# One core, gated attention and a routed FFN: where the first loads queue, and the order of side work on four engines

## The chip, the core and the metric

The kernel runs on one core of a Trainium2 chip. The metric is the device time of one execution in microseconds (us), lower is better; the time of before is the median of three runs. The engines are TensorE (PE in the profile; PEld is its weight load), VectorE (DVE), ScalarE (ACT), GpSimd (POOL) and SyncE (SP), whose queue issues most of the DMAs. Each engine executes its own instructions in order and waits on semaphores where the program says so.

## What is computed

The reference, cut to what matters, with the dequantization of the 4-bit weights written as `dequant`:

```
x = x + tanh(g_xattn) * (0.6 * sigmoid(si[:, :, None] + sj[:, None, :] + b)   # si = ctx . W[:D], sj = ctx . W[D:]
                         + 0.4 * layernorm(x))                                # x is (4, 512, 512), ctx (4, 512, 128)
h = layernorm(x).reshape(2048, 512)
probs = softmax(h @ gate_w.T)                     # 16 experts
vals, idx = top_k(probs, 4);  w = vals / sum(vals)
act_e = silu(h @ Wg_e) * (h @ Wu_e)               # Wg, Wu = dequant(gate_up_packed, gate_up_scales), 512 x 384 each
out = sum over the 4 experts of w * (act_e @ dequant(down_packed, down_scales))
out = out + swiglu(h @ shared_gate_up) @ shared_down
x = x + tanh(g_ffn) * out
```

## The kernel before

The 2,048 tokens are 16 tiles of 128 (`NT`), four to each batch (`TB`). Every product of the FFN is made of three matmuls over high and low fp16 halves, so each tile's activations are split into halves too. The order on each engine is written out by hand.

**Head.** SP issues the four loads of quantization scales (`ld_sc`), then the context and x of batches 0 and 1 (`load_ctx`, `load_x`); ACT issues six small loads (`ld_const`: the two attention vectors `wij`, the bias, the two gates, the router's weights). DVE splits the scales in five steps (L713 to L717), then waits for `ld_const` and makes `wj_all` (L721). PE, per batch, transposes the context (`transpose_ctx`, L1156) and makes the scores (`score_parts`, L1165 and L1168), four batches in a row; ACT copies the transposes (`copy_ctxT`) and takes the sigmoids (`scores`, L573). DVE measures x (`first_stats`: L729, L731, L732), POOL makes the inverse deviations (`inverse_std`, L438) and the first normalization (`scaled_x`, four instructions of L444 per batch), DVE adds the attention (`attend`, L759) and measures again (`second_stats`). POOL's `norm_factors` (L451, L452, L454) then serve ACT's `high_x` (L581, L585) and POOL's `low_x` (L461), after which PE can transpose the tile (`transpose_x`, L1192) and score it for the router (L1198). Meanwhile DVE dequantizes the shared expert (`take_words` L949, `dequant`): the gate and up part until the tick L988, the down part after it.

**Shared expert.** For each tile i of 16, PE runs half of gate and up (L1208), the transposes of the previous tile's activations (L1222), the other half, and the previous tile's down product (L1236). ACT follows with `gate` (L619) and `high_halves` (L626), and DVE with `activations` (L995), `low_halves` (L1000) and `add_y` (L1004). At fixed tiles DVE has side work on top, in `after_shared_slot`: the normalization of batches 2 and 3 at i = 2 to 4, the dequantization of expert 0 (`first_weights`, four parts) at i = 5 to 8, routing at i = 9 and 10, `token_weights` (L794 to L799) at i = 11, `mark` (L1029, L1031) at i = 11 and 12, whose products PE sums into the token lists (`list_tokens`, L1263) after POOL's L495, `lists` at i = 13, tables at i = 14.

**Routed experts.** The tokens go through 72 slots of 128 rows sorted by expert. POOL gathers a slot's rows (`gather`: copy L513, a tiny operation L505, the DMA L516), and adds the result to the output (`add`: copy of indices L524, L505, the DMA L534, with `added`, `yev_done` and `st_out` as its waits). A gather reads what SP stored: the rows (`st_rows`) and the weights (`st_cw`, stored after DVE's `cw_ready`). SP loads the next expert's words and scales (`load_expert`) in the same order as its stores, so the load of expert 1 stands behind the store of the weights. DVE dequantizes the next expert between the slots; PE's slots of an expert wait for its tick L954.

## Time and profile before

| | us |
|---|---|
| runs (median; lowest to highest) | 689.59; 688.93 to 690.56 |
| the profiled execution: its time | 689.59 |
| its span | 687.8 |
| PE busy in the span | 622.2 |
| DVE busy | 495.9 |
| ACT busy | 325.5 |
| POOL busy | 339.1 |

The profiled execution took as long as the median run; 1.79 us of it lie outside the span. A timeline row gives the start, the busy time, the engine, the line and operation, what is written from what, the count, and in brackets the idle time just before it with what ended that idle time. A row with a count stands for that many instructions in a row. Idle time counts only on an engine that others wait for.

### The profile page before, as it was taken

To read this page: it belongs to the slowest core of one execution; us is meant where nothing else is said; L and a number is where in the kernel's file an instruction comes from. 1 tells how busy PE (TensorE), PEld (TensorE's weight loads), DVE (VectorE), ACT (ScalarE), POOL (GpSimd) and SP (SyncE) were. 2 spreads that over 40 slices of the span, in tenths; PEclk is the share of its full clock that TensorE was granted. 3 is DMA by queue.
4 is the path that set the end of the run, shared out by engine and by line. 5 is a ranking of instruction groups with operands and counts; after the bars stand their busy time and mean duration, and the time that the engine had idled before them with its cause. 6 is when DMAs were issued, how large, how long until landed. Compare 5 with 4: busy or idle time off the path is not lost.

```text
span 687.8 us, 17262 instructions
## 1 busy us (share of the span) xinstructions
PE 622.2 (90%) x4394; PEld 376.7 (55%) x4395; DVE 495.9 (72%) x1271; ACT 325.5 (47%) x558; POOL 339.1 (49%) x510
## 2 busy tenths in 40 slices
PE   3768869877898999999999999999999999999992
PEld 2444546445555566565655656565665656566561
DVE  6978788989676758687788767688588878767110
ACT  1763667331343454554445455454555544454541
POOL 2631844115234465555546555564655646565432
PEclk9999989998999999999999999999999999999997
DMA  8670111119156876758587684948767587644532
GB/s 233 220 228 2 62 46 63 48 41 286 51 156 146 201 172 141 170 126 184 111 210 164 143 210 82 227 74 202 175 136 175 118 202 160 148 89 78 91 38 41
DMA packets 49841, 93.72 MB, mean 136 GB/s; under 512 B 8840, under 2 KB 16776, under 8 KB 49816
## 3 DMA queue, kind: packets, MB, share of 16 engines
q0 software_dynamic: 16128, 38.35, 30.0%
q1 hardware_dynamic: 32936, 55.04, 27.4%
q8 instruction: 11, 0.18, 0.1%
q10 hardware_dynamic: 752, 0.04, 0.1%
q14 instruction: 14, 0.11, 0.1%
HBM read 65.16 MB, written 28.24 MB: 136 GB/s over the span
## 4 chain that ended last, share of the span: by engine, by line
PE 74%; DVE 10%; ACT 4%; DMA 4%; POOL 3%; issue 2%; SPq 1%; DVEq 0%; POOLq 0%; ACTq 0%
PE gu_ps L1208 43%; PE bank L1236 20%; PE bank L1248 4%; PE bank L1222 4%; DMA dn_sc<-dn_scale_halves 2%; DMA room_a<-in_ctx 1%; PE gu_ps L1168 1%; DVE act L995 1%; POOL mix_room L495 1%; ACT acth L626 1%; DVE X L1004 1%; DVE acth L1000 1%; PE bank L1165 1%; POOL room_a L461 1%; ACT mix_room L585 1%
## 5 line engine op out<-in xcount | busy, mean ns | idle before, releaser
L1208 PE MATMUL gu_ps<-wgu,mix_room 128*128 x1728 | 305.1, 326 | 3.4 <-DVE tick L954 2.1
L1208 PEld LDWEIGHTS gu_ps<-wgu,mix_room 128*128 128x128 f16 x1728 | 166.2, 98 | 115.1 <-issue 8.0
L1236 PE MATMUL bank<-wdn,aT 128*128 (+1 forms) x792 | 185.3, 379 | 4.2 <-ACT aT L633 3.7
L534 POOL DMA_INDIRECT out<-mix_room,idx_s x72 | 122.7, 1705 | 32.0 <-issue 30.9
L633 ACT ACTIVATE aT<-bank 128x768 f16<-128x768 f16 x88 | 71.2, 810 | 136.9 <-PE bank L1222 132.1
L1236 PEld LDWEIGHTS bank<-wdn,aT 128*128 128x128 f16 x792 | 77.3, 98 | 88.9 <-issue 2.2
L505 POOL TENSOR_TENSOR pool_tick<-ones 128x1 f32<-128x1 f32 x144 | 35.8, 249 | 163.4 <-DMA out<-mix_room,idx_s 86.4
L995 DVE SCALAR_TENSOR_TENSOR act<-gu_ps,wslot,sg x72 | 44.5, 617 | 96.4 <-ACT sg L619 84.4
L626 ACT ACTIVATE acth<-act 128x384 f16<-128x384 f32 x88 | 46.0, 523 | 128.2 <-DVE act L995 128.2
L516 POOL DMA_INDIRECT room_b<-token_rows,idx_g x72 | 76.9, 1067 | 12.2 <-issue 3.7
L1000 DVE TENSOR_TENSOR acth<-act,acth (+1 forms) x88 | 51.1, 580 | 38.2 <-ACT acth L626 37.8
L931 DVE TENSOR_TENSOR wgu<-dq_code,gu_sc 128x768 f16<-128x768 f16 x136 | 73.5, 582 | 2.3
L644 ACT ACTIVATE mix_room<-bank 128x1024 f16<-128x1024 f16 x72 | 73.2, 1017 | 0.0
L1208 PE MATMUL gu_ps<-wgu,xT 128*128 128x384 f16 x384 | 71.3, 339 | 0.0
L619 ACT ACTIVATE sg<-gu_ps 128x384 f32<-128x384 f32 x88 | 43.2, 491 | 59.0 <-PE gu_ps L1208 59.0
L1222 PE MATMUL bank<-id,acth 128*128 128x128 f16 x528 | 44.2, 220 | 9.5 <-ACT acth L626 7.4
L1208 PEld LDWEIGHTS gu_ps<-wgu,xT 128*128 128x128 f16 x384 | 37.5, 101 | 25.5 <-issue 5.0
L513 POOL COPY idx_g<-room_b 128x1 int32 (+1 forms) x72 | 39.3, 546 | 23.3 <-PE bank L1248 11.8
L1222 PEld LDWEIGHTS bank<-id,acth 128*128 128x128 f16 x528 | 36.3, 98 | 23.5 <-ACT acth L626 11.8
L1248 PE MATMUL bank<-id,room_b 128*128 128x128 f16 x576 | 44.4, 220 | 0.0
L937 DVE TENSOR_TENSOR wdn<-dn_code,dn_sc 128x384 f16<-128x384 f16 x136 | 43.5, 361 | 0.7
L650 ACT ACTIVATE mix_room<-bank 128x512 f32<-128x512 f32 x72 | 41.8, 580 | 3.0 <-PE bank L1236 3.0
(157 smaller groups left out, 594.6 us busy)
## 6 DMA issues: line engine op xcount, KB each, us to landing
dn_sc<-dn_scale_halves SPq DMA_DIRECT2D x34, 384.0 KB
dn_raw<-in_L_ffn_down_packed SPq DMA_DIRECT2D x48, 256.0 KB
gu_sc<-gu_scale_halves SPq DMA_DIRECT2D x34, 192.0 KB
X<-in_x SPq DMA_DIRECT2D x4, 1024.0 KB, 8.1
token_rows<-room_a SPq DMA_DIRECT2D x16, 256.0 KB, 2.0
out<-X SPq DMA_DIRECT2D x4, 1024.0 KB, 11.6
gu_raw<-in_L_ffn_gate_up_packed SPq DMA_DIRECT2D x16, 192.0 KB
gu_raw<-in_L_ffn_gate_up_packed SPq DMA_DIRECT2D x16, 191.9 KB
```

What stands on the lines that cost most here:

```text
L516: nc.gpsimd.indirect_dma_start(xg[:, b, :], None, rows_dram[:, :], bass.IndirectOffsetOnAxis(idx_g[:, b:b + 1], 0)).then_inc(xg_ld[b], 16)
L534: nc.gpsimd.indirect_dma_start(out[:, :], bass.IndirectOffsetOnAxis(idx_s[:, b:b + 1], 0), y_sb[:, b, :], None, compute_op=ALU.add).then_i ...
L626: nc.scalar.activation(acth[:, b, 0, :], act[:, b, :], ACT.Copy).then_inc(ah_done, 1)
L633: nc.scalar.activation(aT[:, b].rearrange("p a c t -> p (a c t)"), at_ps, ACT.Copy).then_inc(aT_done, 1)
L644: nc.scalar.activation(xTs[:, b, :], xT_ps, ACT.Copy).then_inc(xTs_done, 1)
L931: link(nc.vector.tensor_tensor(wgu[:, buf, hl, c, :], dq_code[:, :], gu_sc[:, buf, hl, :], ALU.mult), wait=False)
L995: nc.vector.scalar_tensor_tensor(act[:, b, :], gu_ps[:, 2 + b, 0:I], weight, sg[:, b, :], ALU.mult, ALU.mult).then_inc(act_done, 1)
L1000: nc.vector.tensor_tensor(acth[:, b, 1, :], act[:, b, :], acth[:, b, 0, :], ALU.subtract).then_inc(al_done, 1)
L1208: mm = nc.tensor.matmul(ps[b][:, 0:I], x(xp * HC + c), wgu[:, w, wp, c, col:col + I], start=(c == 0 and xp == 0 and wp == 0), stop=(c == H ...
L1222: mm = nc.tensor.transpose(at_ps[:, k * P:(k + 1) * P], acth[:, b, hl, t * P:(t + 1) * P], id16[:, :])
L1236: mm = nc.tensor.matmul(y_ps[0 if shared else b][:, :], aT[:, b, ap, t, :], wdn[:, w, wp, t, :], start=(n == 0), stop=(n == 3 * IC - 1))
L1248: mm = nc.tensor.transpose(xT_ps[:, k * P:(k + 1) * P], chunk_h(halves[:, k // HC, :], k % HC), id16[:, :])
```

## The change

Six edits, on five engines:

- The loads of the context and of x of batches 0 and 1 move from SP's queue to ACT's, in the order context 0, context 1, x 0, contexts 2 and 3, then a wait for the scales, then x 1. The six small loads move from ACT's queue to SP's, behind the scales.
- POOL: `scaled_x(1)` moves behind `norm_factors(0)`, and `scaled_x(3)` behind `norm_factors(2)`. On DVE, `x_factors(3)` moves behind `second_stats(2)` to match.
- ACT: the first two tiles' `gate` both stand ahead of both `high_halves`.
- DVE: `attend(3)` and `second_stats(3)` go from i = 4 to i = 5, the first part of expert 0's dequantization from i = 5 to i = 4.
- DVE: `token_weights` goes from i = 11 to i = 13, ahead of `lists`.
- POOL's `add`: the wait for the slot's result comes first and the copy of the indices last, the last add waits for all earlier ones, and the tables count the padding slot to the last expert, in place of a minimum.

```diff
@@ block.sync
-            load_ctx(0)
-            load_x(0)
-            for b in range(1, B):
-                load_ctx(b)
-            load_x(1)
+            for k in range(2):
+                sp.dma_start(wij[:, k:k + 1], xattn_w.rearrange("o (k p) -> k p o", p=P)[k],
+                             allow_slow_non_contiguous=True).then_inc(ld_const, 16)
+            sp.dma_start(bias[:, :], xattn_b.unsqueeze(0).broadcast_to([P, 1])).then_inc(ld_const, 16)
+            sp.dma_start(gates[:, 0:1], g_xattn.unsqueeze(0).broadcast_to([P, 1])).then_inc(ld_const, 16)
+            sp.dma_start(gates[:, 1:2], g_ffn.unsqueeze(0).broadcast_to([P, 1])).then_inc(ld_const, 16)
+            sp.dma_start(gws[:, :], gate_w).then_inc(ld_const, 16)
@@ block.gpsimd
             inverse_std(0, 1)
-            scaled_x(1)
             inverse_std(1, 0)
             norm_factors(0)
+            scaled_x(1)
             low_halves_x(0)
...
             scaled_x(2)
-            scaled_x(3)
             inverse_std(1, 2)
             norm_factors(2)
+            scaled_x(3)
             low_halves_x(2)
...
-            def add(s, b):
-
-                pool.wait_ge(st_out, 16 * (B + 1))
+            def add(s, b, all_before=False):
+
+                pool.wait_ge(yev_done, s + 1)
                 if not isinstance(s, int) or s >= 2:
                     pool.wait_ge(added[b], 8 * (s - b))
-                nc.gpsimd.tensor_copy(idx_s[:, b:b + 1], tok[:, bass.ds(s, 1)]).then_inc(idx_s_ready, 1)
-                pool.wait_ge(idx_s_ready, s + 1)
...
-                pool.wait_ge(yev_done, s + 1)
+                if all_before:
+                    pool.wait_ge(added[1 - b], 8 * (s + b))
+                pool.wait_ge(st_out, 16 * (B + 1))
+                nc.gpsimd.tensor_copy(idx_s[:, b:b + 1], tok[:, bass.ds(s, 1)]).then_inc(idx_s_ready, 1)
+                pool.wait_ge(idx_s_ready, s + 1)
                 hold_wait()
@@ block.scalar
+            load_ctx(0)
+            load_ctx(1)
+            load_x(0)
+            load_ctx(2)
+            load_ctx(3)
+            a.wait_ge(ld_sc, 64)
+            load_x(1)
             a.wait_ge(ld_const, 16 * 6)
...
             for i in range(2):
-                activate(i, i)
+                gate(i, i)
+            for i in range(2):
+                high_halves(i, i)
             copy_aT(0, 0)
@@ block.vector
-                step(nc.vector.tensor_tensor(odd_f[:, :], cum_f[:, E - 1:E], odd_f[:, :], ALU.add))
-                step(nc.vector.tensor_scalar(pairs_i[:, :], odd_f[:, :], 0.5, -2.0, ALU.mult, ALU.add), wait=False)
+                step(nc.vector.tensor_tensor(cum_f[:, E - 1:E], cum_f[:, E - 1:E], odd_f[:, :], ALU.add))
+                step(nc.vector.tensor_scalar(pairs_i[:, :], cum_f[:, E - 1:E], 0.5, -2.0, ALU.mult, ALU.add), wait=False)
...
-                    step(nc.vector.tensor_scalar(slot_i[:, :], slot_f[:, :], float(E - 1), None, ALU.min), wait=False)
+                    step(nc.vector.tensor_copy(slot_i[:, :], slot_f[:, :]), wait=False)
...
                 if i == 3:
                     x_factors(2)
-                    x_factors(3)
                     attend(2)
                     second_stats(2)
+                    x_factors(3)
                 if i == 4:
+                    first_weights(0)
+                if i == 5:
                     attend(3)
                     second_stats(3)
-                if i == 5:
-                    first_weights(0)
...
-                if i == 11:
-                    token_weights()
...
                 if i == 13:
+                    token_weights()
                     lists()
```

Three places in the order of instructions show what moved. On ACT, where the shared expert begins, before (`xT` are the copied transposes of x, `sg` is the gate, `acth` the high half, `aT` the copied transposes of the activations):

```order
L590 ACTIVATE xT<-bank 128x1024 x2
L619 ACT_TABLE_LOAD
L619 ACTIVATE sg<-gu_ps 128x384
L626 ACTIVATE acth<-act 128x384
L619 ACTIVATE sg<-gu_ps 128x384
L626 ACTIVATE acth<-act 128x384
L633 ACTIVATE aT<-bank 128x768 x2
```

and of the change:

```order
L593 ACTIVATE xT<-bank 128x1024 x2
L622 ACT_TABLE_LOAD
L622 ACTIVATE sg<-gu_ps 128x384 x2
L629 ACTIVATE acth<-act 128x384 x2
L636 ACTIVATE aT<-bank 128x768 x2
```

The second tile's gate now stands ahead of the first tile's high half.

On POOL, at batches 2 and 3 (`X` is the first normalization, `room_a` the low halves of batch 2), before:

```order
L438 TENSOR_TENSOR rstd<-veps,mhalf 128x4 x2
L444 TENSOR_SCALAR X<-X,lnA,lnB 128x512 x8
L438 TENSOR_TENSOR rstd<-veps,mhalf 128x4
L451 TENSOR_SCALAR xs<-rstd 128x4
L452 TENSOR_SCALAR xm<-rstd 128x4
L454 TENSOR_TENSOR xm<-xm,mv 128x4
L461 TENSOR_TENSOR room_a<-mix_room,room_a 128x512 x4
```

and of the change:

```order
L435 TENSOR_TENSOR rstd<-veps,mhalf 128x4 x2
L441 TENSOR_SCALAR X<-X,lnA,lnB 128x512 x4
L435 TENSOR_TENSOR rstd<-veps,mhalf 128x4
L448 TENSOR_SCALAR xs<-rstd 128x4
L449 TENSOR_SCALAR xm<-rstd 128x4
L451 TENSOR_TENSOR xm<-xm,mv 128x4
L441 TENSOR_SCALAR X<-X,lnA,lnB 128x512 x4
L458 TENSOR_TENSOR room_a<-mix_room,room_a 128x512 x4
```

Four of the eight large instructions now stand directly ahead of the first low half of batch 2. The same holds in the head for batches 0 and 1.

On DVE, i = 4 to the start of i = 6 (L995 to L1004 are a tile's own three steps, L759 to L732 `attend` and `second_stats`, L901 to L931 the first part of the dequantization), before:

```order
L995 SCALAR_TENSOR_TENSOR act<-gu_ps,shared_w,sg 128x384
L1000 TENSOR_TENSOR acth<-act,acth 128x384
L1004 SCALAR_TENSOR_TENSOR X<-bank,X 128x512
L759 SCALAR_TENSOR_TENSOR X<-xT,tg,X 128x512 x4
L729 BN_STATS stats<-X 128x6 x4
L731 BN_AGGR mv<-stats 128x2 x4
L732 TENSOR_SCALAR veps<-mv 128x4
L995 SCALAR_TENSOR_TENSOR act<-gu_ps,shared_w,sg 128x384
L1000 TENSOR_TENSOR acth<-act,acth 128x384
L1004 SCALAR_TENSOR_TENSOR X<-bank,X 128x512
L901 TENSOR_SCALAR dq_sign<-gu_half 128x768
L902 TENSOR_SCALAR dq_mag<-gu_half 128x768
```

and of the change:

```order
L906 TENSOR_SCALAR dq_sign<-gu_half 128x768
L907 TENSOR_SCALAR dq_mag<-gu_half 128x768
L922 TENSOR_TENSOR dq_mag<-dq_mag,dq_sign 128x768
L928 TENSOR_SCALAR dq_code<-dq_mag 128x768
L936 TENSOR_TENSOR wgu<-dq_code,gu_sc 128x768 x2
L1000 SCALAR_TENSOR_TENSOR act<-gu_ps,shared_w,sg 128x384
L1005 TENSOR_TENSOR acth<-act,acth 128x384
L1009 SCALAR_TENSOR_TENSOR X<-bank,X 128x512
L764 SCALAR_TENSOR_TENSOR X<-xT,tg,X 128x512 x4
L734 BN_STATS stats<-X 128x6 x4
L736 BN_AGGR mv<-stats 128x2 x4
L737 TENSOR_SCALAR veps<-mv 128x4
```

The two pieces of side work have changed places around a tile's own steps.

## Rows read from the trace of the kernel before

**Rows 1.** Windows: stretch, length, busy per engine, granted clock, DMA share, GB/s.
```profile
230.00:640.00 410.00, 408.26 (x2882) 245.51 (x2881) 306.47 (x765) 204.25 (x369) 234.71 (x368) 1.00 0.68 152
```

**Rows 2.** Timeline of the head, all engines, columns as told above.
```profile
7.09 0.48 DVE L713 TENSOR_SCALAR wgu<-wgu 128x612 f32<-128x612 f32 x1 [3.84 <-DMA wgu<-in_L_ffn_down_scales]
...
9.54 0.20 ACT L563 ACTIVATE tg<-gates 128x2 f32<-128x2 f32 x1 [4.59 <-DMA mix_room<-in_L_ffn_gate_w]
...
12.49 1.11 PE L1156 MATMUL bank<-id,room_a 128*128 128x128 f32 x4 [2.60 <-DMA room_a<-in_ctx]
...
24.43 3.03 POOL L444 TENSOR_SCALAR X<-X,lnA,lnB 128x512 f32<-128x512 f32 x4 [1.83 <-DVE lnA L752]
...
28.35 0.56 DVE L949 COPY gu_half<-gu_raw 128x768 uint16<-128x768 uint16 x1 [0.76 <-DMA dn_sc<-dn_scale_halves]
...
42.58 0.06 DVE L988 MEMSET tick<- 128x1 f32 x1
...
45.53 9.23 PE L1208 MATMUL gu_ps<-wgu,xT 128*128 128x384 f16 x48
```

**Rows 3.** Timeline: one DVE operation pair, alone and beside POOL's work.
```profile
30.60 1.02 DVE L931 TENSOR_TENSOR wgu<-dq_code,gu_sc 128x768 f16<-128x768 f16 x2
...
36.02 2.83 DVE L931 TENSOR_TENSOR wgu<-dq_code,gu_sc 128x768 f16<-128x768 f16 x2
```

**Rows 4.** Timeline where the shared expert begins, ACT, DVE and PE.
```profile
52.08 0.52 ACT L626 ACTIVATE acth<-act 128x384 f16<-128x384 f32 x1 [0.68 <-DVE act L995]
...
53.11 0.42 DVE L914 TENSOR_SCALAR dn_bits<-dn_raw,dn_shift 128x384 int32<-128x384 int32 x1
...
54.80 0.49 ACT L619 ACTIVATE sg<-gu_ps 128x384 f32<-128x384 f32 x1 [2.20 <-PE gu_ps L1208]
...
58.81 2.10 PE L1236 MATMUL bank<-wdn,aT 128*128 128x512 f16 x9 [1.56 <-ACT aT L633]
```

**Rows 5.** Timeline: PE's first transposes of batch 1.
```profile
70.54 0.64 PE L1192 MATMUL bank<-id,room_a 128*128 128x128 f16 x8 [2.97 <-POOL room_a L461]
```

**Rows 6.** Timeline from i = 4 to i = 6, DVE, POOL and PE.
```profile
87.02 0.62 DVE L995 SCALAR_TENSOR_TENSOR act<-gu_ps,shared_w,sg 128x384 f32<-128x384 f32 x1
...
89.30 3.63 DVE L759 SCALAR_TENSOR_TENSOR X<-xT,tg,X 128x512 f32<-128x512 f32 x4
...
91.15 1.24 POOL L461 TENSOR_TENSOR room_a<-mix_room,room_a 128x512 f16<-128x512 f32 x1 [1.68 <-ACT mix_room L585]
...
92.44 1.04 PE L1192 MATMUL bank<-id,room_a 128*128 128x128 f16 x8 [2.92 <-POOL room_a L461]
...
97.44 0.62 DVE L995 SCALAR_TENSOR_TENSOR act<-gu_ps,shared_w,sg 128x384 f32<-128x384 f32 x1 [1.39 <-ACT sg L619]
...
104.93 0.62 DVE L995 SCALAR_TENSOR_TENSOR act<-gu_ps,shared_w,sg 128x384 f32<-128x384 f32 x1 [0.74 <-ACT sg L619]
```

**Rows 7.** Timeline at i = 11 and 12: token weights, first mark, first list.
```profile
148.21 0.41 DVE L794 TENSOR_TENSOR r_exp<-r_exp,sel 128x256 f32<-128x256 f32 x1
...
150.01 1.49 DVE L1029 TENSOR_TENSOR mix_room<-pos_slot,slot_h 128x1280 f16<-128x1280 f16 x1
...
154.96 1.17 PE L1263 MATMUL bank<-mix_room,room_a 128*128 128x80 f16 x16 [2.78 <-POOL mix_room L495]
```

**Rows 8.** DMA issues: line's tiles, queue, count, KB each, us from issue to landing.
```profile
token_rows<-cw SPq DMA_DIRECT2D x1, 128.0 KB, 3.0
```

**Rows 9.** Timeline from the first gather to the fourth expert's words.
```profile
172.33 0.19 POOL L513 COPY idx_g<-room_b 128x1 int32<-128x1 int32 x1 [2.46 <-DVE tick L865]
...
186.08 2.12 PE L1208 MATMUL gu_ps<-wgu,mix_room 128*128 x12 [2.10 <-DVE tick L954]
...
198.26 2.27 SPq L310 DMA_DIRECT2D gu_raw<-in_L_ffn_gate_up_packed  x2
...
216.74 0.56 DVE L949 COPY gu_half<-gu_raw 128x768 uint16<-128x768 uint16 x1 [4.17 <-DMA dn_sc<-dn_scale_halves]
```

**Rows 10.** Timeline of the end, POOL.
```profile
677.77 0.19 POOL L505 TENSOR_TENSOR pool_tick<-ones 128x1 f32<-128x1 f32 x1 [2.20 <-DMA out<-mix_room,idx_s]
```

More of the change, by code:

```diff
@@ L348, in _ @@
                 sp.dma_start(sc_all[:, columns(k)], spread(ap, k)).then_inc(ld_sc, 16)
-            def load_ctx(b):
-                sp.dma_start(ctxs[:, b * TB:(b + 1) * TB, :], ctx_t[b]).then_inc(ld_ctx[b], 16)
-            def load_x(b):
-                sp.dma_start(X[:, b * TB:(b + 1) * TB, :], x_t[b]).then_inc(ld_x[b], 16)
-            load_ctx(0)
-            load_x(0)
-            for b in range(1, B):
-                load_ctx(b)
-            load_x(1)
+            for k in range(2):
[5 more added lines that the diff above has]
+            sp.dma_start(gws[:, :], gate_w).then_inc(ld_const, 16)
             sp.wait_ge(vs, SPLIT_STEPS)
@@ L371, in _ @@
             for b in range(2, B):
-                load_x(b)
+                sp.dma_start(X[:, b * TB:(b + 1) * TB, :], x_t[b]).then_inc(ld_x[b], 16)
             load_words(sp, gu_packed[0], dn_packed[0], 1)
@@ L547, in _ @@
             for k in range(-4, 0):
-                add(2 * inner + 4 + k, k % 2)
+                add(2 * inner + 4 + k, k % 2, all_before=k == -1)
             for b in range(2):
@@ L553, in _, with load_ctx, load_x @@
         def _(a):
-            for k in range(2):
-                a.dma_start(wij[:, k:k + 1], xattn_w.rearrange("o (k p) -> k p o", p=P)[k],
-                             allow_slow_non_contiguous=True).then_inc(ld_const, 16)
-            a.dma_start(bias[:, :], xattn_b.unsqueeze(0).broadcast_to([P, 1])).then_inc(ld_const, 16)
-            a.dma_start(gates[:, 0:1], g_xattn.unsqueeze(0).broadcast_to([P, 1])).then_inc(ld_const, 16)
-            a.dma_start(gates[:, 1:2], g_ffn.unsqueeze(0).broadcast_to([P, 1])).then_inc(ld_const, 16)
-            a.dma_start(gws[:, :], gate_w).then_inc(ld_const, 16)
+            def load_ctx(b):
+                a.dma_start(ctxs[:, b * TB:(b + 1) * TB, :], ctx_t[b]).then_inc(ld_ctx[b], 16)
+            def load_x(b):
+                a.dma_start(X[:, b * TB:(b + 1) * TB, :], x_t[b]).then_inc(ld_x[b], 16)
+            load_ctx(0)
[5 more added lines that the diff above has]
+            load_x(1)
             a.wait_ge(ld_const, 16 * 6)
```

## The prediction, made before the changed kernel ran

> **What bounds the kernel now.** I read the windows first, then the timeline of everything outside the long steady part, and last the waits of PE. From 230 to 640 us PE is busy 408.26 of 410 us [rows 1]: there nothing on another engine costs time unless it makes PE wait, and no matmul is added or taken away. So the change can act only in the head (0 to 45 us), in the shared expert with its side work (45 to 186), at the first expert boundaries (186 to 217) and in the tail. What the reader is to see in the timeline is who is waited for in each.
>
> In the head PE cannot run its first gate and up product before 45.53; the dequantized weights were ready at 42.58, so DVE had 2.95 us of slack there and the x path (ACT, POOL) set the time [rows 2]. At 58.81, 70.54 and 92.44 PE had sat idle for 1.56, 2.97 and 2.92 us, in each case for the chain DVE, POOL, ACT, and not because of its own work [rows 4 to 6]. From 104.93 on, where DVE had waited only 0.74 us for a gate [rows 6], the timeline shows DVE in steady work up to the marks, and PE's first list waits 2.78 us for the marks' products [rows 7]. So up to about 170 us DVE's queue and POOL's are the clock of this kernel, and every microsecond added to them is paid.
>
> **The change part by part.** The sum is made against the profiled execution, 689.59 us (span 687.8 and 1.79 outside), which is also the median.
>
> *Loads in the head.* SP now issues the scales and six small loads, ACT the large ones. Context 1, for which PE waited until 12.49 behind x 0, comes earlier. But PE's scores also need `wj_all`, which follows the scales (7.09) and DVE's five split steps of about 3.5 us, and the small loads, which landed for ACT at 9.54 and are now queued behind the scales, some 1.9 us later [rows 2]. ACT's tanh waits for them, and its copy of the first context stands behind that. I expect the scores to begin near 12.3 instead of 13.6 (12.49 and 1.11 of transposes). The bounds are 10.9 (the split alone) and 15; PE's chain gains about 1.3. DVE gains nothing, since its first statistics follow `wj_all`: I add 0.6 for scales that share the DMA engines with a megabyte of contexts and x. Its next work is a chain of its own up to 28.35, where the shared expert's words are taken.
>
> *`scaled_x(1)` behind `norm_factors(0)`.* Its four instructions took 3.03 us at 24.43, beside statistics, and slowed nothing [rows 2]. They now run after 31, beside the dequantization. The price of that neighbour is seen at 36.02: a pair that takes 1.02 us alone took 2.83 beside two of POOL's instructions, about 0.9 for each [rows 3]. Four instructions of 0.76 hold DVE between 0 and 3.03 us; I take 2.6, near the upper end, since DVE has no other kind of work there. One more low half than before falls into the stretch (0.9). The tick moves from 42.58 to 42.58 + 0.6 + 2.6 + 0.9 = 46.7, past PE's 45.53: the slack is gone and DVE sets the start, +1.15 (from -2.3, if PE's whole gain counts, to +3). The row shows that the two engines shut each other out. The Trainium skill, SBUF — State Buffer, "SBUF: two separate sides", calls the port that they share an exclusive lock, held for the whole instruction; by that rule the four would cost DVE their full 3.03 and the sum would be 0.4 higher.
>
> *Both gates ahead of both high halves.* Before, the first high half ran at 52.08, while PE made tile 1's product. Now it stands behind tile 1's gate, which could not begin before 54.80 and takes 0.49 [rows 4]: it runs at 55.3, 3.2 us later. DVE's low half waits for it, and queued behind that on DVE stand the last two parts of the down weights (begun at 53.11), the second activation, the tick that PE's down product needs, `attend(1)` and the second statistics. DVE had nothing left to do ahead of it. PE's transposes lose 1.6, but the down product at 58.81 and the x path at 70.54 lose the full 3.2 [rows 4, 5]. In return the second gate would be ready sooner, which nobody waits for. I take +3.2 (2.5 to 3.3).
>
> *`scaled_x(3)` behind `norm_factors(2)`.* Its four instructions now stand directly ahead of the low half of tile 8, which began at 91.15 and for which PE waited until 92.44 [rows 6]. With `x_factors(3)` after the statistics they cannot start before POOL's factors are done, near 89.5, and last 3.0 to 3.8: the low half slips by 1.4 to 2.1, I take 1.8. What leaves the stretch before it, DVE's small factor steps and POOL's products after 83 us, was hidden.
>
> *`attend(3)` and its statistics for the first dequantization.* The activation of i = 5 slips with PE to 97.44 + 1.8 = 99.2. A tile's own steps take 87.02 to 89.30 = 2.28, and attend with statistics 89.30 to 96.05 (97.44 less its 1.39 of wait) = 6.75 [rows 6], of which 0.35 is POOL's nearness; I take 6.4. The activation of i = 6 then runs at 99.2 + 2.3 + 6.4 = 107.9 instead of 104.93. At i = 4 the shorter dequantization only lengthens an idle spell. This and the step above are together +3.0 (2.0 to 4.0), and they are paid in full because DVE's stretch without slack starts there.
>
> *`token_weights` from i = 11 to i = 13.* It leaves 148.21 to 150.01, so the marks come 1.8 us earlier, and PE was waiting for them [rows 7]: -1.8 (-1.0 to -2.2). At i = 13 it stands ahead of the lists, which so stay where they were. But the weights' store now runs last: it takes 3.0 us to land [rows 8], is issued about 1.2 us before the first gather's 172.33, and POOL's first gather waits for it, some 1.8 later [rows 9], while PE arrives 1.8 earlier. The first transposes of gathered rows had several microseconds of cover, and PE idled 2.10 before 186.08 anyway: +0.6 (0 to 2).
>
> *What SP queues behind it.* Expert 1's load follows the weights' store, so it starts near 171 instead of 150. A load with a megabyte ahead of it took from 198.26 to 216.74 [rows 9]; for 2.3 of 3.3 MB that is 12.9 us, so it lands near 184, just when DVE wants it: +0.3 (0 to 4).
>
> *`add`.* The copy of indices now follows the waits. In the steady part it delays each add by some 0.3 us, hidden, since the next user comes a slot later and PE is full [rows 1]. Only the last add ends the kernel: it already waited for the one before until 677.77 [rows 10], so its new wait is free, and the copy (0.19, [rows 9]) with its handoff and a register load makes +0.35 (0.2 to 0.9). The tables' edit swaps one instruction for an equal one: 0.
>
> **The sum**: 1.15 + 3.2 + 3.0 - 1.8 + 0.6 + 0.3 + 0.35 = +6.8, so 696.4 us.
>
> **The rivals.** *The head gains.* If POOL's four products mostly fall between DVE's instructions, or are done before it begins, the slack of 2.95 holds and PE's head is up to 2.3 shorter: 696.4 - 3.45 = 693.0. For it speaks that POOL waits 1.83 before its products now [rows 2]; against it, 36.02.
>
> *The scales come late.* ACT's large loads meet them on the DMA engines. The bound is 12.4, when before everything up to context 1 had landed, against 7.09 [rows 2]; with 3.5 us in place of 0.6 it gives 699.3. The Trainium skill, DMA: Bandwidth & Descriptors, "Issuing engines are not separate DMA queues", says that DMAs of all issuing engines run on the same 16 engines and interleave. By that rule the small loads in front lose their lead and this rival is the time; no row of before has two large queues at once.
>
> *Expert 1's words come late.* With gathers beside them the load takes the whole 18.5 us; DVE stands for 4 us at its first boundary: 700.1.
>
> *Slack takes up the early delays.* The one mechanism that ends faster: DVE waits in many small spells between 58 and 105. If it reaches the activation of i = 6 at its old 104.93 whatever came before, the terms 1.15, 3.2 and 3.0 vanish together, and with the gathers under cover 689.6 - 1.8 + 0.35 = 688.1 remains. It decides as soon as those spells are waits that a later start shortens. Against it: they are waits for ACT and POOL, which are fed by DVE itself, and the activation at 87.02 had none.
>
> **How the numbers follow.** The forecast has 51 in 100; the head's gain 17, late scales 12, late words 12, slack 8 (5 faster, 3 about the same). A measurement of this kernel can tell about 0.2%, or 1.4 us. The range goes from the head's gain with a little more, 692.6, to late words, 700.6; the bounds of the single terms lie within it unless several go one way. Faster 0.05, same 0.03, slower 0.92.
>
> **What would show it.** In the profile of the changed kernel: the tick of the shared expert's gate and up weights near 46.7 and PE's first long product right behind it; ACT's first high half right after the second gate, and PE's first down product 4.4 later than 58.81; PE's first transposes of tile 8 after a wait for POOL of 4 to 5 us; the marks 1.8 closer to their activation; a gather that waits for the stored weights. The prediction is wrong if PE's product at 45.53 begins before 44, if the first down product moves by less than 2, or if DVE waits noticeably in the stretch after i = 6.

## The result, and the profile after

| | before | after |
|---|---|---|
| runs (median; lowest to highest), us | 689.26; 688.67 to 690.56 | 712.18; 711.02 to 712.79 |
| ratio (95% interval) | 1 | 1.033 (1.031 to 1.0349) |
| the profiled execution's span, us | 687.8 | 710.1 |
| mean granted clock of PE | 0.982 | 0.953 |

The changed kernel is 3.3% slower, some 23 us. The forecast of 696.4 had the direction and less than a third of the size, and its range ended at 700.6. The timeline of the changed kernel, in the places of [rows 2], [rows 4] and [rows 6] (lines are now 4 or 5 higher; DVE, ACT, POOL and PE together; a line of three dots stands for lines that are left out):

```profile
10.21 0.48 DVE L718 TENSOR_SCALAR wgu<-wgu 128x612 f32<-128x612 f32 x1 [6.96 <-DMA wgu<-in_L_ffn_down_scales]
...
14.07 1.87 PE L1169 MATMUL bank<-wij,room_b 128*128 128x1 f32 x8 [7.75 <-DVE wj_all L726]
...
30.99 0.56 DVE L954 COPY gu_half<-gu_raw 128x768 uint16<-128x768 uint16 x1 [1.60 <-DMA dn_sc<-dn_scale_halves]
31.71 4.38 POOL L441 TENSOR_SCALAR X<-X,lnA,lnB 128x512 f32<-128x512 f32 x4
...
47.76 0.06 DVE L993 MEMSET tick<- 128x1 f32 x1
...
47.97 2.40 PE L1212 MATMUL gu_ps<-wgu,xT 128*128 128x384 f16 x7 [2.08 <-DVE tick L993]
...
58.77 0.51 ACT L629 ACTIVATE acth<-act 128x384 f16<-128x384 f32 x1
...
65.49 2.98 PE L1240 MATMUL bank<-wdn,aT 128*128 128x512 f16 x9 [3.02 <-ACT aT L636]
...
101.66 1.04 PE L1196 MATMUL bank<-id,room_a 128*128 128x128 f16 x8 [4.73 <-POOL room_a L458]
...
102.75 4.00 PE L1212 MATMUL gu_ps<-wgu,xT 128*128 128x384 f16 x12
...
117.35 0.62 DVE L1000 SCALAR_TENSOR_TENSOR act<-gu_ps,shared_w,sg 128x384 f32<-128x384 f32 x1
...
122.67 0.64 PE L1196 MATMUL bank<-id,room_a 128*128 128x128 f16 x8 [2.97 <-POOL room_a L458]
...
151.41 3.61 PE L1212 MATMUL gu_ps<-wgu,xT 128*128 128x384 f16 x12
```

Read against the rows of before, these give a ledger of delays. The split steps of the scales: 7.09 to 10.21. The tick of the gate and up weights: 42.58 to 47.76. PE's first down product: 58.81 to 65.49, 6.7 late. Tile 8's transposes: 92.44 to 101.66, 9.2 late; the product of twelve matmuls behind them took 4.00 (before: 3.27). The activation of i = 6: 104.93 to 117.35, 12.4 late; and after the wait for `sel` a product of twelve matmuls takes 3.61 where before's took 2.13, at a lower clock of PE: the activation of i = 11 is 14.2 late. From there, in the places of [rows 7], [rows 8] and [rows 9]:

```profile
162.36 1.48 DVE L1034 TENSOR_TENSOR mix_room<-pos_slot,slot_h 128x1280 f16<-128x1280 f16 x1
...
185.06 0.38 SPq L386 DMA_DIRECT2D token_rows<-cw  x1
185.48 1.56 SPq L310 DMA_DIRECT2D gu_raw<-in_L_ffn_gate_up_packed  x2
...
188.32 0.19 POOL L510 COPY idx_g<-room_b 128x1 int32<-128x1 int32 x1 [6.11 <-DMA token_rows<-cw]
189.22 1.25 POOL L513 DMA_INDIRECT room_b<-token_rows,idx_g  x1 [0.44 <-issue]
...
192.76 5.29 SPq L393 DMA_DIRECT2D out<-X  x3
...
196.70 1.01 PE L1252 MATMUL bank<-id,room_b 128*128 128x128 f16 x8 [4.71 <-DMA room_b<-token_rows,idx_g]
...
203.95 2.15 PE L1212 MATMUL gu_ps<-wgu,mix_room 128*128 x12 [1.31 <-DVE tick L959]
```

The first mark is 12.35 late, so 1.8 were won, as forecast. Then POOL's first gather waits for the stored weights, its DMA needs 7.5 us to land (189.22 to 196.70), and the first routed product is 17.9 late (186.08 to 203.95). The steady part adds 2, and the end:

```profile
694.38 1.57 POOL L533 DMA_INDIRECT out<-mix_room,idx_s  x1 [0.25 <-issue]
...
694.62 3.78 PE L1240 MATMUL bank<-wdn,aT 128*128 x9 [1.05 <-ACT aT L636]
...
698.44 0.60 ACT L653 ACTIVATE mix_room<-bank 128x512 f32<-128x512 f32 x1 [4.01 <-PE bank L1240]
699.98 0.18 POOL L530 COPY idx_s<-room_b 128x1 int32 x1 [4.03 <-DMA out<-mix_room,idx_s]
...
700.69 1.57 POOL L533 DMA_INDIRECT out<-mix_room,idx_s  x1 [0.25 <-issue]
```

The last wait [rows 10] is now for the add before: 694.38 to 699.98. The windows say how much PE's clock took part (length, then busy us of PE, PEld, DVE, ACT, POOL, then the granted clock, DMA share, GB/s); after:

```profile
0.00:45.00 45.00, 17.15 (x108) 12.61 (x110) 34.15 (x144) 23.33 (x36) 20.23 (x39) 0.82 0.80 224
45.00:60.00 15.00, 11.45 (x71) 6.59 (x69) 7.41 (x20) 3.70 (x5) 0.00 (x0) 0.74 0.33 108
...
95.00:120.00 25.00, 18.54 (x148) 11.13 (x148) 17.64 (x30) 13.62 (x20) 12.52 (x16) 0.80 0.12 43
```

In the same stretches of before this column says 1.00, 1.00 and 0.98, but it can't be compared as it stands. Two lines of before show why:

```profile
42.15 1.04 PE L1192 MATMUL bank<-id,room_a 128*128 128x128 f16 x8 [1.56 <-POOL room_a L461]
...
93.54 3.27 PE L1208 MATMUL gu_ps<-wgu,xT 128*128 128x384 f16 x12
```

Eight transposes took 1.04 us here, where before's column says 1.00; the changed kernel's, at 42.22, took 1.04 too, and there the column says 0.50. So the columns differ in the head where the work ran equally fast, and with them the means in the table above. And tile 8's slow product lies in the changed kernel's window from 95 us on, but ahead of it in before (85 to 110: 0.86). What PE's clock took is read from the same products in both: the four first long products of the head took 10.4 us in place of 9.2, the down product at 65.49 took 2.98 (2.10), tile 8's 4.00 (3.27), that after `sel` 3.61 (2.13), those at 197.51 and 694.62 took 3.19 and 3.78 (2.11 each); one went the other way (3.48 at 173.02, before 3.85).

### The profile page after: what moved, and what is told of

Its sections match the earlier page's. It is cut to its first block, busy times and chain, and to the rows that moved or that the text cites. A ratio compares the mean times of both kernels' runs of the same rounds, so it can differ in the third digit from the quotient of the medians.

```text
span 710.1 us, 17265 instructions
## 1 busy us (share of the span) xinstructions
PE 626.5 (88%) x4394; PEld 376.3 (53%) x4395; DVE 495.4 (70%) x1271; ACT 325.5 (46%) x558; POOL 343.2 (48%) x510
## 4 chain that ended last, share of the span: by engine, by line
PE 69%; DVE 14%; DMA 5%; issue 4%; ACT 3%; POOL 2%; SPq 2%; DVEq 0%; POOLq 0%; ACTq 0%
PE gu_ps L1212 41%; PE bank L1240 19%; PE bank L1252 4%; PE bank L1226 4%; DMA dn_sc<-dn_scale_halves 3%; DVE act L1000 1%; DVE wgu L936 1%; DMA wgu<-in_L_ffn_down_scales 1%; ACT acth L629 1%; DVE stats L734 1%; DMA room_b<-token_rows,idx_g 1%; DVE X L1009 1%; POOL X L441 1%; DVE dq_mag L922 1%; DVE mix_room L1034 1%
## 5 line engine op out<-in xcount | busy, mean ns | idle before, releaser
L1240 PE MATMUL bank<-wdn,aT 128*128 (+1 forms) x792 | 188.4, 384 | 5.7 <-ACT aT L636 5.1
L533 POOL DMA_INDIRECT out<-mix_room,idx_s x72 | 120.4, 1672 | 17.5 <-issue 17.3
L530 POOL COPY idx_s<-room_b 128x1 int32 (+1 forms) x72 | 19.7, 274 | 179.7 <-DMA out<-mix_room,idx_s 108.4
L513 POOL DMA_INDIRECT room_b<-token_rows,idx_g x72 | 78.8, 1094 | 10.8 <-issue 1.1
L1212 PE MATMUL gu_ps<-wgu,xT 128*128 128x384 f16 x384 | 75.9, 354 | 2.1 <-DVE tick L993 2.1
L510 POOL COPY idx_g<-room_b 128x1 int32 (+1 forms) x72 | 60.3, 838 | 24.4 <-PE bank L1252 13.8
L1212 PEld LDWEIGHTS gu_ps<-wgu,xT 128*128 128x128 f16 x384 | 39.0, 105 | 30.2 <-issue 11.2
```

The costliest lines, as they stand in the source:

```text
L510: nc.gpsimd.tensor_copy(idx_g[:, b:b + 1], tok[:, bass.ds(s, 1)]).then_inc(idx_g_ready, 1)
L513: nc.gpsimd.indirect_dma_start(xg[:, b, :], None, rows_dram[:, :], bass.IndirectOffsetOnAxis(idx_g[:, b:b + 1], 0)).then_inc(xg_ld[b], 16)
L533: nc.gpsimd.indirect_dma_start(out[:, :], bass.IndirectOffsetOnAxis(idx_s[:, b:b + 1], 0), y_sb[:, b, :], None, compute_op=ALU.add).then_i ...
L1212: mm = nc.tensor.matmul(ps[b][:, 0:I], x(xp * HC + c), wgu[:, w, wp, c, col:col + I], start=(c == 0 and xp == 0 and wp == 0), stop=(c == H ...
L1240: mm = nc.tensor.matmul(y_ps[0 if shared else b][:, :], aT[:, b, ap, t, :], wdn[:, w, wp, t, :], start=(n == 0), stop=(n == 3 * IC - 1))
```

## The experiments

Ratios are to the runs of before on the same chip, with their 95% interval; 0.1% is 0.7 us. Each single edit was put alone into the kernel before, and then the costly ones were taken apart. Places in the traces are given against before's; where the head of a kernel is the same code, they still differ by some 2 us from the start of the shared expert on (its first gate came between 48.74 and 50.99, in before at 50.90), so "relative" means against that first gate.

**The head: loads, `scaled_x(1)`, and both.** First the two alone, then together.

```diff
+ SP: scales, then the six small loads;  ACT: ctx 0, ctx 1, x 0, ctx 2, ctx 3, (scales landed), x 1      # b_loads
- scaled_x(1); inverse_std(1, 0); norm_factors(0)
+ inverse_std(1, 0); norm_factors(0); scaled_x(1)                                                       # b_scaled1; b_loads_sc1 has both
```

> The kernel before with the edit of the head's loads alone (contexts, x 0 and x 1 on ACT's queue, the six small loads on SP's behind the scales). In the changed kernel DVE's first split step moved from 7.09 to 10.21 us and the take of the shared words from 28.35 to 30.99. Theory 1 (scales share the DMA engines with ACT's queue, and the loss meets slack on DVE): the split again begins near 10.2, the tick of the gate and up weights comes 2.6 later, at 45.2, just inside PE's 45.53, and the run costs 0 to 1.5 us, not 2.6. Theory 2 (the late scales push everything): +2.6 us or more. A rival in which the loads are innocent: the split begins near 7.1 and the time does not change.

> The kernel before with scaled_x(1) alone moved behind norm_factors(0). Theory 1 (POOL's four products hold DVE's dequantization, which has 2.95 us of slack before PE wants the weights): the tick at 42.58 moves to 45.0 to 46.3 and the run costs 0 to 1 us. Theory 2 (the products fall between DVE's instructions): the tick stays within 0.5 of 42.58, and the time is the same or shorter.

> Before, with the loads exchanged and scaled_x(1) behind norm_factors(0), nothing else. Alone the loads cost 0.39% and moved the tick of the gate and up weights to 46.52; scaled_x(1) alone moved it by 2.4 us and cost nothing, because PE was not waiting for it. Theory: the two draw on one slack. Together the tick comes near 47.8, as in the changed kernel, PE's first long product right behind it at about 48.0, and the ratio is 1.006 or more, above the 1.004 of the two alone. Rival: the slack is still there for scaled_x(1), and the ratio is 1.004 as with the loads alone.

Loads alone 1.0039 (1.0019 to 1.0059), `scaled_x(1)` alone 1.0001 (0.9972 to 1.0029), both 1.005 (1.0031 to 1.0069). In the timeline of the loads alone:

```profile
9.88 0.48 DVE L714 TENSOR_SCALAR wgu<-wgu 128x612 f32<-128x612 f32 x1 [6.64 <-DMA wgu<-in_L_ffn_down_scales]
...
46.52 0.06 DVE L989 MEMSET tick<- 128x1 f32 x1
46.73 3.54 PE L1209 MATMUL gu_ps<-wgu,xT 128*128 128x384 f16 x11 [3.94 <-DVE tick L989]
```

and of `scaled_x(1)` alone:

```profile
30.57 4.38 POOL L444 TENSOR_SCALAR X<-X,lnA,lnB 128x512 f32<-128x512 f32 x4
34.35 1.47 DVE L931 TENSOR_TENSOR wgu<-dq_code,gu_sc 128x768 f16<-128x768 f16 x2
...
42.86 1.15 POOL L461 TENSOR_TENSOR room_a<-mix_room,room_a 128x512 f16<-128x512 f32 x1 [1.12 <-ACT mix_room L585]
42.98 1.92 DVE L931 TENSOR_TENSOR wgu<-dq_code,gu_sc 128x768 f16<-128x768 f16 x2
...
44.96 0.06 DVE L988 MEMSET tick<- 128x1 f32 x1
45.17 5.05 PE L1208 MATMUL gu_ps<-wgu,xT 128*128 128x384 f16 x22
```

The scales' split comes 2.8 us later than before once ACT's large loads are beside them (9.53 to 10.76 in the four profiles with the loads moved, 5.48 to 7.09 in those of before's head), and DVE, which waits for them, carries 3.9 us to the tick: 3.0 at its next stretch of dequantization (28.35 to 31.32), and 1.0 because POOL's fourth low half, 0.4 us behind the tick in before, now falls ahead of it. `scaled_x(1)` alone moves the tick by 2.4: 1.65 are lost beside POOL's four products, and 0.9 beside that fourth low half (42.86), where DVE's pair took 1.92 in place of 1.03; it had started 0.16 earlier. PE comes no later than without the edit: the slack took it. Together the tick is at 47.55 and PE's product at 47.75, 1.0 behind that of the loads alone, so both edits do draw on the same slack. The ratio of the pair (expected: 1.006 or more) lies 0.1% above the loads alone; the intervals overlap, so the times don't separate theory and rival; the rows, of one profile each, speak for the theory.

**Both gates first.**

```diff
- activate(0, 0); activate(1, 1)
+ gate(0, 0); gate(1, 1); high_halves(0, 0); high_halves(1, 1)      # b_gates
```

> The kernel before with both gates ahead of both high halves on ACT, alone. Theory: the first high half moves from 52.08 to 55.3, the first down product from 58.81 to 62, the x path at 70.54 to 73.7, and the run costs 3.1 to 3.3 us. Rival (slack in the small waits between 58 and 105 takes it up): under 1 us.

1.0055 (1.0028 to 1.0081). The first high half came at 55.25 and the down product at 61.97, each 3.2 later than before; 4.1 at i = 6. The ratio and its interval are 3.8 us, 1.9 to 5.6. DVE waited 3.69 us for that high half, as in the changed kernel.

**`scaled_x(3)`, and the exchange of `attend(3)` with the first dequantization.**

```diff
- scaled_x(3); inverse_std(1, 2); norm_factors(2)                   # b_scaled3, with x_factors(3) after second_stats(2)
+ inverse_std(1, 2); norm_factors(2); scaled_x(3)
- i == 4: attend(3); second_stats(3)    i == 5: first_weights(0)
+ i == 4: first_weights(0)              i == 5: attend(3); second_stats(3)      # b_swap; undone in a_noswap
+ i == 4: first_weights(0); attend(3); second_stats(3)                          # b_both4
```

> The kernel before with scaled_x(3) moved behind norm_factors(2) and x_factors(3) behind second_stats(2), nothing else. Theory 1 (the four products stand ahead of the low half of tile 8, for which PE waits): the transposes of tile 8 start 2 us later relative to those of tile 4 (21.9 us between them before, 24.1 in the changed kernel), and the run costs 1.5 to 2.5 us. But attend(3) at i = 4 now waits for products that come later, so DVE's activation of i = 5 may slip by 1 to 3 us more. Rival: DVE at i = 4 has slack and the low half is not what PE waits for: 0.

> The kernel before with attend(3) and its statistics exchanged with the first part of expert 0's dequantization, nothing else. Theory 1 (DVE idles at i = 4, where PE waits for tile 8 anyway, and pays at i = 5): the activation of i = 6 runs 1.5 to 2.5 us later relative to tile 8's transposes (12.5 us before, 15.7 in the changed kernel), and all later marks keep that; the run costs 1.5 to 2.5 us. Rival: both pieces are as long as each other beside POOL and nothing moves.

> The changed kernel with attend(3) and its statistics back at i = 4 and the first part of the dequantization back at i = 5; all other edits stay. Alone the exchange cost 1.19%. If its cost adds to the others', this version takes 1.021 of before (some 704 us), and batch 3's first transposes on PE no longer wait. If the other edits had already made the room that the exchange takes (PE late anyway), 1.028 or more stays.

> Before, with the first part of the dequantization moved from i = 5 to i = 4, ahead of attend(3) and its statistics, which stay at i = 4. In the exchange alone DVE stood idle for 4.69 us at the end of i = 4, and PE waited 2.96 us for batch 3's first low half. Theory: the cost of the exchange is that batch 3's statistics come 8.9 us later than before; here they come only some 3.5 later, so PE waits at most 1 us there and the ratio is 0.999 to 1.003. Rival: the cost is DVE's work next to POOL's and the late activations; the activation of i = 5 is then 2 us or more late here and nothing is given back at i = 6, and the ratio is 1.005 or more.

`scaled_x(3)` alone: 1.0035 (1.0016 to 1.0054); PE waited 5.00 us for tile 8's low half instead of 2.92, and reached it 2.8 later, relative. The exchange alone: 1.0119 (1.0079 to 1.0159), the dearest edit of all. Its timeline:

```profile
95.89 0.62 DVE L995 SCALAR_TENSOR_TENSOR act<-gu_ps,shared_w,sg 128x384 f32<-128x384 f32 x1 [4.69 <-ACT sg L619]
...
98.17 4.53 DVE L759 SCALAR_TENSOR_TENSOR X<-xT,tg,X 128x512 f32<-128x512 f32 x4
...
105.73 0.62 DVE L995 SCALAR_TENSOR_TENSOR act<-gu_ps,shared_w,sg 128x384 f32<-128x384 f32 x1
...
111.06 0.73 PE L1192 MATMUL bank<-id,room_a 128*128 128x128 f16 x8 [2.96 <-POOL room_a L461]
...
111.85 3.59 PE L1208 MATMUL gu_ps<-wgu,xT 128*128 128x384 f16 x12
...
141.39 3.30 PE L1208 MATMUL gu_ps<-wgu,xT 128*128 128x384 f16 x12
```

What the reader is to see: DVE is idle for 4.69 us at the end of i = 4, then does `attend(3)` at 98.17 where before did it at 89.30. The activation of i = 6 is 2.5 late (relative). Then comes what I had not looked for: batch 3's low halves hang on these statistics, and PE stands 2.96 us for the first of them at 111.06 (before: at 109.00 with no wait), after which its product runs 3.59 instead of 2.11. A second product at reduced clock, at 141.39, makes it 5.6 at i = 11. The profiled execution was the fastest of the four (694.0 us, median 697.4), so its rows account for some 5 of the 8.2 us. With the exchange undone the changed kernel took 1.0248 (1.0203 to 1.0293), so in company it is worth about 0.8% (0.3 to 1.3%), and PE's wait for batch 3 and the reduced clock after `sel` were gone there. It doesn't vanish; whether it adds in full is open, as the interval holds both forecasts.

With `attend(3)` back at i = 4 but behind the dequantization: 1.0043 (1.0014 to 1.0073). The wait for batch 3's first low half is gone, as the theory had it, but the ratio is between the two forecasts: the activation of i = 5 is 2.1 late, relative, and PE waits 1.51 us for a low half of batch 2 instead, so that part of the rival holds. Some 3.0 of the 8.2 us stay with `attend(3)` at i = 4, and 5.2 come with its place.

```profile
99.61 0.62 DVE L995 SCALAR_TENSOR_TENSOR act<-gu_ps,shared_w,sg 128x384 f32<-128x384 f32 x1
...
103.48 0.64 PE L1191 MATMUL bank<-id,room_a 128*128 128x128 f16 x8 [1.51 <-POOL room_a L461]
```

**`token_weights`, and what SP issues behind it.**

```diff
- i == 11: token_weights()
+ i == 13: token_weights(); lists()                                  # b_tokw
+ load_expert(1) ahead of sp.wait_ge(cw_ready, 1)                    # b_tokw_ahead, on top
+ sp.wait_ge(xg_ld[0], 16); sp.wait_ge(xg_ld[1], 16) ahead of the stores out<-X      # b_tokw_hold, on top
```

> The kernel before with token_weights alone moved from i = 11 to i = 13. Theory 1 (the gather of slot 0 is caught behind the load of expert 1, which SP now issues in the same moment): the marks come 1.8 us earlier, the first gather takes about 7 us to land as in the changed kernel (189.22 to 196.56), PE stands for 4 to 5 us before slot 0's transposes, and the run costs 3 to 4 us. Theory 2 (only the later store of the weights costs): the gather lands in 3 to 4 us, and the run is between 1.5 faster and 1 slower.

> token_weights at i = 13 as in the run of that edit alone, but SP loads expert 1 before it waits for the weights' store, so the load runs before the first gather. Theory 1 (the first gather is slow because it shares the DMA engines with that load): the gather of slot 0 lands 3 to 4 us after its DMA starts instead of 5.7, PE waits under 1 us for it, slot 0 starts 2 to 4 us earlier relative to i = 9 than with the edit alone, and the run comes to the time of before or up to 2 us under it. Theory 2 (a gather simply takes this long after the store of the weights): no change against the edit alone.

> Before, with token_weights at i = 13, expert 1's load ahead of the wait for the weights, and the four stores of x (1 MB each) held on SP until the first two gathers have landed. Theory: what makes the first gather slow is the traffic that the late store of the weights releases. Then the gather lands within 3 to 4 us, PE waits under 1.5 us for it, slot 0 comes 1 to 2 us earlier than in before (measured from the same start of the shared expert) and the ratio is 0.996 to 1.000. Rival: the gather is late because it waits for the store of the weights itself, or is slow in any case; then PE still waits 3 us or more and the ratio is 1.005 or above.

1.0051 (1.0031 to 1.0072); 1.0098 (1.006 to 1.0137); 1.0004 (0.9983 to 1.0026). POOL's first gather and PE's first transposes of its rows, in the three kernels:

```profile
172.96 1.25 POOL L516 DMA_INDIRECT room_b<-token_rows,idx_g  x1 [0.42 <-issue]
...
178.68 0.61 PE L1247 MATMUL bank<-id,room_b 128*128 128x128 f16 x8 [2.95 <-DMA room_b<-token_rows,idx_g]
```

```profile
170.55 32.34 SPq L396 DMA_DIRECT2D out<-X  x4
...
174.32 1.25 POOL L516 DMA_INDIRECT room_b<-token_rows,idx_g  x1 [0.44 <-issue]
...
182.82 1.01 PE L1247 MATMUL bank<-id,room_b 128*128 128x128 f16 x8 [5.76 <-DMA room_b<-token_rows,idx_g]
```

```profile
175.63 1.25 POOL L518 DMA_INDIRECT room_b<-token_rows,idx_g  x1 [0.42 <-issue]
...
179.42 0.61 PE L1249 MATMUL bank<-id,room_b 128*128 128x128 f16 x8 [0.97 <-DMA room_b<-token_rows,idx_g]
...
181.02 18.94 SPq L398 DMA_DIRECT2D out<-X  x4
```

The same gather takes 5.7 us with expert 1's load beside it, 8.5 with the stores of x (the first idea, to move the load ahead, only let the stores in), and 3.8 with next to nothing beside it (the DMA engines' share in these stretches was 0.8 to 0.9, 1.0 and 0.4). That is the cause: contention with whatever SP had queued behind the late store. With it gone the edit costs nothing that these times show, but wins nothing either. The expectation for the load moved ahead, a gather of 3 to 4 us, failed, and so did that of a gain for the last. From first mark to first routed product before took 36.1 us, these take 40.1, 43.3 and 37.3: without contention, the wait for the stored weights takes back what the marks gain.

**`add` and the tables.**

```diff
+ new order in every add, all_before in the last, tables              # b_add
+ new order in the first two and the last four adds only, tables      # b_add_tail
+ new order in the first two adds and the loop only, tables           # b_add_loop
```

> The kernel before with add's waits ahead of its copy, the last add's extra wait and the tables' edit, nothing else. Theory 1 (in the steady part everything is hidden, at the end a register load, the copy and two handoffs stand behind the last result): from ACT's last copy of y to the last add's DMA 2.25 us instead of 1.40, so +0.85 us, and no more. Theory 2 (the later copies push gathers or collide with DVE, so that PE waits more often in the steady part): from slot 0's first product to the last down product 490.7 us as in the changed kernel instead of 488.8, so about 2 us on top.

> Before, with the new order in add for the first two and the last four adds alone (the loop keeps the old), and the tables' edit. The three together cost 0.43%: 2.0 us of it between slot 0 and the last down product, the rest from the last y to the last add. Theory: the loop's order costs the 2.0, so here only the end's 1 us is left: ratio 1.001 to 1.0025. Rival: the tables' edit is what slows the steady part; then this run and the next show it both.

> Before, with the new order in add everywhere but in the last four adds, and the tables' edit. Theory as in the run before it: the loop's order costs 2.0 us in the steady part and nothing at the end: ratio 1.0025 to 1.0035, with the time from the last y to the last add at 1.4 us as in before. Rival (tables): the same steady cost in both runs.

1.0043 (1.0025 to 1.0061); 1.0005 (0.9984 to 1.0027); 1.0021 (1.0005 to 1.0037). From the first routed product to the last down product before took 488.8 us, these 490.8, 489.3 and 491.7. The 14 profiles with the old order in the loop took 488.2 to 490.4 (mean 489.4), the four with the new one 490.7 to 491.7 (mean 491.0). So the loop's order costs 1 to 3 us in the steady part, and the tables, which all three have, show no cost. The times of the last two, with their intervals, don't separate them. The waits of PE between 230 and 664 us, for its transposes of activations (waited for, us in total, times, longest), before:

```profile
PE bank L1222 <- issue: 1.5, 3, 0.8
```

and with the new `add`:

```profile
PE bank L1224 <- issue: 3.8, 6, 0.8
```

Before, the copy of indices stood under the previous gather; now it and its handoff stand between the wait and the DMA. Why that makes PE wait 0.8 us at three more slots is not settled: the rows name nothing that it waits for. At the end, in the kernel with the new order in the tail only:

```profile
674.76 1.57 POOL L536 DMA_INDIRECT out<-mix_room,idx_s  x1 [0.26 <-issue]
...
679.82 0.18 POOL L533 COPY idx_s<-room_b 128x1 int32 x1 [3.48 <-DMA out<-mix_room,idx_s]
```

An add that is waited for takes 5.06 us from issue to landing here (5.09 and 5.13 in two others, 5.60 at the end of the changed kernel). Before, the last add ran 3.99 us after the issue of the one before it (673.78 to 677.77), so it cannot have waited for that one: it began 0.15 us after ACT's copy of its result had ended. From that copy's start to the last add's end before took 1.40 us, `b_add` 3.41: 2.0 for the wait.

**Context 1 ahead of x 0, to beat both.**

```diff
- load_ctx(0); load_x(0); load_ctx(1)
+ load_ctx(0); load_ctx(1); load_x(0)                                 # b_ctx1, b_ctx1_more
```

> Before, with one exchange in SP's queue: context 1 ahead of x 0. PE waited until 12.49 for context 1 behind a megabyte of x. Theory from the head loads' run: in that run it was the scales that came late, not the order of the contexts; here they are untouched, so the tick of the shared expert's weights stays within 1 us of before's 42.58, PE's scores come 1 to 2 us earlier, and the ratio is 0.998 to 1.001. Rival: DVE's first statistics wait for x 0, which now lands about 1 us later, and carry that to the tick and on: 1.001 to 1.003.

> The same kernel as b_ctx1, context 1 ahead of x 0 in SP's queue, timed in more rounds, since its first interval, 0.9951 to 1.0005, leaves open whether it beats before. If PE's earlier scores carry through: 0.997 to 0.999. If the 1.0 us seen in its profile is the clock of PE's first transposes, which differs between profiles of the same head: 1.000.

0.9978 (0.9951 to 1.0005), and again with more rounds 0.9986 (0.9965 to 1.0007). PE's second context came at 9.88 in place of 12.49 in the second of them, and the first long product was at 43.22 right behind the tick. Both point to a gain of 0.1 to 0.2%, and neither interval leaves out 1: whether it beats before is open.

## Why the prediction was wrong, point by point

The seven single edits cost 0.39, 0.01, 0.55, 0.35, 1.19, 0.51 and 0.43%, together 3.43%, against 3.3% measured. Within their intervals, some 0.7% for the sum, they add, so the forecast can be judged term by term (0.1% is 0.7 us; a single one is known to about 2 us, the exchange to about 3).

| term of the sum | forecast, us | measured alone, us |
|---|---|---|
| loads and `scaled_x(1)` | +1.15 | +3.4 |
| gates | +3.2 | +3.8 |
| `scaled_x(3)` and the exchange | +3.0 | +2.4 and +8.2 (+5.7 in company) |
| `token_weights`, gather, load | -0.9 | +3.5 |
| `add` | +0.35 | +3.0 |

- **What bounds the kernel**: held ahead of 170 us, where, once the head's slack was spent, every delay was paid; the rival *slack takes up the early delays* fell with that, and *the head gains* with the tick, which came at 47.76 (forecast 46.7; that it is near is partly luck, the loads' term being too small and that of the four products too large). The steady loop, which the prediction left out of the places where the change could act, cost 1 to 3 us.
- **Loads in the head**: wrong. "I add 0.6 for scales that share the DMA engines" was 2.8 at the split and 3.0 where DVE takes up the stretch, and the small loads in front of PE's scores came at 12.49 (before 9.54). The rival *the scales come late* is what happened, and its 699.3 was nearer than the forecast. PE's scores then began at 14.07, not near 12.3, so "PE's chain gains about 1.3" fell too. The rule of the Trainium skill, DMA: Bandwidth & Descriptors, "Issuing engines are not separate DMA queues", was the better guide here: the trace agrees with it: 7.09 to 10.21, with the same bytes to load in all, but a second queue at work beside the scales.
- **`scaled_x(1)`**: right in kind, not in its parts. The four products cost DVE 1.65 us, not 2.6, and the low half its 0.9 as forecast (1.92 in place of 1.03 for the pair beside it); together 2.4 at the tick. That they are free until the slack is spent was right. What I read as DVE's 2.95 us of slack is 0.2 in six other profiles of the same head, where PE's last two score products took 1.10 us each and not 2.05. The exclusive lock of the Trainium skill (SBUF — State Buffer, "SBUF: two separate sides"), read as the prediction reads it, would have cost DVE the four instructions' whole 3.03. The trace of this run does not agree with that: they took 4.38 there, and DVE lost 1.65; whether each of DVE's instructions there needs the shared port no run shows.
- **Gates**: right in mechanism; 3.8 (1.9 to 5.6) against 3.2.
- **`scaled_x(3)`**: right in place (PE's wait for POOL at tile 8, 4.73 in the changed kernel, as listed under what would show it), 2.8 instead of 1.8.
- **The exchange**: the worst miss. "They are paid in full because DVE's stretch without slack starts there" followed DVE alone. The statistics of batch 3 feed POOL's factors and low halves, and PE's transposes of batch 3 wait for those; and no term priced PE's clock. Forecast +3.0 with `scaled_x(3)`; the exchange alone took 8.2. I had listed for every moved step who waits on DVE, and not who waits on POOL.
- **`token_weights`**: the gain of 1.8 at the marks was exact. "+0.6 (0 to 2)" for the gather failed: it counted the store and its wait, and took the gather's own length as fixed. Expert 1's words came in time, as forecast (+0.3), but their load, and x's stores behind it, met the gather. The rival *expert 1's words come late* has the same price and another victim.
- **`add`**: "hidden, since the next user comes a slot later and PE is full" failed by 1 to 3 us over some 70 slots, and "it already waited for the one before until 677.77, so its new wait is free" failed by 2.0 in the kernel with the new `add` alone: the row named a DMA, and its start was 3.99 us after an issue whose landing takes 5.06.
- **The clock**: the forecast had no term for it. The product after a wait of PE took 3.59 (wait 2.96, the exchange alone), 3.61 and 3.78 us (waits 1.31 and 1.05, the changed kernel) in place of some 2.1. Part of this was there already: before's own product at tile 8 took 3.27, the changed kernel's 4.00.

## What to carry to other kernels

A step that is moved has to be followed to the last engine that uses it, not to the first that is late: the dearest edit here was late for PE through two other engines. What stands in a DMA queue behind a late store moves with it, and an indirect gather in its way took up to twice as long; holding the bulk back until the gather has landed took the measured cost away. A wait of PE can cost more than its length: behind waits of 1.05 to 4.7 us the next product ran at a lower clock in some profiles, and in others not.

## What the runs showed of the hardware that was not expected

- The length of one gather of 128 rows followed the traffic beside it: 3.8, 5.7, 7.5 and 8.5 us.
- PE's granted clock differed between executions of the same head code: PE's last two score products took 2.05 each in some profiles (before's among them) and 1.10 in others (that of the new `add` alone, for one), and the first long product came at 45.53 in the one and 43.29 in the other. At the end the same down product took 2.11 in some kernels and 3.11 to 3.78 in others. Between the score products the durations show it (2.05 against 1.10), not the column of the granted clock, which is 1.00 for both. About half and full speed are the two levels, 1.2 and 2.4 GHz, and a product between them ran in part at each; the fall came after waits of PE, but the same wait (1.04 us at the last down product) was not followed by one in every kernel.
- Four of POOL's large instructions took 3.03 us beside DVE's statistics and 4.38 beside its dequantization, while DVE lost 1.65: each slowed the other.
